# Tensor product in two chunks, convolution with an unsummed vector part, one operand of VectorE's products in PSUM

## The chip, the cores and the metric

The kernel is one program on one core of a Trainium2 chip. The metric is the device time of one execution in microseconds (us). The times shown below are of three executions; the profile is of a further one, whose own time is given beside its span.

## The reference, cut to what matters

A graph network on 12,500 nodes with 32 features and 200,000 edges (src, dst), four layers, each of which normalizes x and adds its result to x. The first averages over neighbours three times (and beside it a small edge network computes 256 weights per edge, which the last layer uses), the third is attention. The change touches the second and the fourth:

```python
# layer 2, tensor product: 9 edge numbers (1 + 3 + 5) with the 32 = 8 + 8*3 features of the source node,
# six couplings (le, ln, lo) with fixed tables CG and weights W, summed over edges into dst
for n, (le, ln, lo) in enumerate(COMBOS):
    msg_lo += einsum("ea,eib,abc,io->eoc", sh_le, node_ln[src], CG[n], W[n])
out = segment_sum(msg, dst)
# layer 4, convolution: s (8) and v (8x3) of the source, y0 and y1 (3) of the edge,
# four 8x8 weight blocks per edge, w = MLP(edge features)
m0 = w_a @ (s * y0) + w_d @ (v . y1) * C110
m1 = (w_b @ s) * y1 + w_c @ (v * y0)
out = ALPHA * segment_sum(cat(m0, m1), dst) + self_interaction(h)
```

## The kernel before, in words

Nodes lie on 128 partitions, edges in 522 supersteps of 384 edges (S = 522, 3 edges per partition, T = 3), sorted by dst. All six edge passes (three of propagation, the tensor product, attention, the convolution) walk these supersteps in one sweep. A loop turn has six supersteps (U = 6, so 87 turns; attention takes nine) and each engine has its own program for it: `tp_turn` and `cv_turn` are defined for DVE, SP, ACT and PE, and `back(here, before, u, k)` names the superstep k places behind place u, so that an engine works on a superstep k places after the one that is current. Semaphores alone tie the engines together.

In every pass GpSimd (POOL) issues three indirect gathers per superstep (`gather`, L1037, the DMA itself at L1048), one of 128 rows of the node table for each j, into one of six slots of `rows`. SP loads the edges' indices (`load_idx`, three supersteps per load, L867) and their numbers. ACT makes for every superstep a one-hot matrix of 384 edges by a window of 64 nodes (`make_onehot`: three Square at L1085, one Relu at L1090). PE multiplies messages by one-hot into PSUM, the sum over edges. DVE adds the window to `acc` (`add_window`, L450), at a column that it reads into a register first.

**Tensor product.** DVE forms the outer product of 32 features and 9 edge numbers, 864 elements per partition, in one instruction (`multiply`, L541) into one of two slots of `prod`. PE scatters it in three chunks of 96 columns (L1340), ACT copies the three sums from PSUM (L1138), and PE folds them with `w_fold`, three chunks of 96x32 (L1330), to the 32 outputs. POOL may refill a slot of `rows` once `prod_ready` says that it is multiplied.

**Convolution.** SP loads `sh` (4 numbers per edge, L1014) and `w_in` (256 weights per edge, 384 KB per superstep, L1016) once `msg_ready` of the slot's last use has come. ACT writes 40 columns of `source` (L1228, and three at L1230). DVE runs one superstep behind: `cv_products` (L803 for 576 elements, then three of 192 at L808), `cv_source` (L786) for the next superstep, `cv_sums` (L816, 1152 elements reduced to 144), `cv_source_dots` (L794), `cv_scale` (L822), `add_window`. PE scatters 72 columns (`CVM`, L1446), and after the sweep `cv_fold` brings the 72 sums to 32 (L1466). DVE reads the six columns of a turn in one go (`lagging_columns`, with a range check for each, L432); in the tensor product it reads each by itself. POOL waits for `msg_ready`.

In the order of DVE's convolution:

```python
products(u-1); source(u); sums(u-1); source_dots(u); scale(u-1); add_window(u-4)
```

## Time and profile before

| what | value |
|---|---|
| median of 3 runs | 13044.49 us (13035.8 to 13058.94) |
| profiled execution, its own time | 13014.94 us |
| its span, first to last instruction | 13013.1 us |
| busy share PE, DVE, ACT, POOL | 59%, 39%, 41%, 69% |
| tensor product, first to last gather issued | 6166.3 to 8209.0 us |
| convolution, first to last gather issued | 10633.7 to 12845.3 us |

The busy share of an engine is an average over six passes with different limits, so it says little by itself; a pass is read on its own, from windows of time. A POOL instruction of the gathers is the making of its descriptors; the DMA lands later. "idle <-X" gives the idle time ahead of an instruction and what ended it; "issue" is idle time with no visible release. A matmul of 32-bit numbers stands as two records, so the nine of a scatter are 18. PEclk is the granted share of TensorE's full clock.

### The profile page before, as it was taken

The numbers are of one execution on the slowest core, as the hardware profiler recorded it, in microseconds if no ns is written. First come the engines' busy times: TensorE is split into PE (matmuls) and PEld (weight loads), VectorE is DVE, ScalarE is ACT, GpSimd is POOL, SyncE is SP. The second block draws the span as 40 slices with busy tenths as digits, with TensorE's granted clock in tenths as the row PEclk, the third lists the DMA queues.
The fourth block names the chain that finished last, engine by engine and source line by source line (L and its number), as shares of the span: only waits on it lengthen the run. The fifth ranks groups of instructions, "written<-read, shape, count | busy, mean of one in ns | idle before, by whom it ended". The sixth has DMA issues, their size and how long they took to land.

```text
span 13013.1 us, 215818 instructions
## 1 busy us (share of the span) xinstructions
PE 7629.6 (59%) x36858; PEld 5704.2 (44%) x36858; DVE 5104.6 (39%) x13242; ACT 5397.7 (41%) x18359; POOL 9040.3 (69%) x9404
## 2 busy tenths in 40 slices
PE   4666666666666666665999999755555542222225
PEld 2333334333334333334999999644444431111114
DVE  2111111111111111112333333466666668888884
ACT  3333332333333333332333333265665544444442
POOL 6777775777776777775777777377777747666673
PEclk9999999999999999999999999999999975555555
DMA  2222222333332222221111111244444424444442
GB/s 58 53 53 53 53 53 46 53 53 53 53 53 47 53 53 53 53 53 42 17 17 17 17 16 17 54 108 106 106 106 105 106 66 105 105 107 105 105 106 56
DMA packets 1580345, 825.74 MB, mean 63 GB/s; under 512 B 1037408, under 2 KB 1483974, under 8 KB 1579269
## 3 DMA queue, kind: packets, MB, share of 16 engines
q1 hardware_dynamic: 1279621, 593.61, 18.5%
q0 software_dynamic: 300672, 231.52, 11.6%
q8 instruction: 23, 0.38, 0.0%
q14 instruction: 29, 0.24, 0.0%
HBM read 598.58 MB, written 225.35 MB: 63 GB/s over the span
## 4 chain that ended last, share of the span: by engine, by line
POOL 27%; issue 22%; DVE 19%; PE 16%; DMA 7%; DVEq 5%; ACT 2%; POOLq 1%; ACTq 0%; SPq 0%
POOL rows L1048 27%; PE psum L1277 5%; DMA rows<-tab,idx 5%; DVE msg L816 4%; DVE arena L808 4%; PE psum L1298 3%; PE psum L1268 3%; PE psum L1252 2%; DVEq L432 2%; DMA rows<-tab_tp,idx 2%; DVE arena L656 1%; PE psum L1390 1%; DVEq L439 1%; DVE score L647 1%; DVE arena L633 1%
## 5 line engine op out<-in xcount | busy, mean ns | idle before, releaser
L1048 POOL DMA_INDIRECT rows<-tab,idx x4698 | 4437.9, 945 | 1608.8 <-issue 1515.2
L1085 ACT ACTIVATE dist<-iota,rel 128x64 f32<-128x64 f32 (+1 forms) x9396 | 2647.6, 345 | 426.8 <-DVE off L414 236.4
L1298 PE MATMUL psum<-onehot,rows 128*33 128x64 f32 x9396 | 1324.9, 312 | 2301.8 <-DMA rows<-tab,idx 1407.4
L1298 PEld LDWEIGHTS psum<-onehot,rows 128*33 128x33 f32 x9396 | 959.8, 167 | 3172.4 <-issue 3047.4
L1048 POOL DMA_INDIRECT rows<-tab_cv,idx x1566 | 1549.3, 989 | 813.1 <-issue 377.5
L1048 POOL DMA_INDIRECT arena<-tab_kv,idx x1566 | 1482.2, 946 | 791.7 <-issue 484.7
L450 DVE TENSOR_TENSOR acc<-acc,psum 33x64 f32 (+2 forms) x2610 | 555.4, 213 | 3705.5 <-PE psum L1298 3686.5
L1048 POOL DMA_INDIRECT rows<-tab_tp,idx x1566 | 1566.7, 1000 | 576.1 <-issue 440.1
L1090 ACT ACTIVATE onehot<-dist,one 128x192 f32<-128x192 f32 (+1 forms) x3132 | 1507.2, 481 | 756.3 <-PE psum L1446 446.1
L1340 PE MATMUL psum<-onehot,arena 128*96 128x64 f32 x9396 | 1641.0, 371 | 79.3 <-DVE arena L541 78.2
L1112 ACT ACTIVATE arena<-psum,b 64x384 f32<-64x384 f32 x522 | 300.6, 576 | 3248.6 <-PE psum L1268 3248.6
L1340 PEld LDWEIGHTS psum<-onehot,arena 128*96 128x96 f32 x9396 | 1543.3, 278 | 172.9 <-issue 132.2
L1446 PE MATMUL psum<-onehot,msg 128*72 128x64 f32 x3132 | 512.3, 336 | 1759.2 <-DVE acc L450 1586.6
L1277 PE MATMUL psum<-w,arena 65*128 65x256 f32 x3132 | 1528.8, 661 | 0.0
L1446 PEld LDWEIGHTS psum<-onehot,msg 128*72 128x72 f32 x3132 | 414.7, 233 | 1856.8 <-DVE acc L450 1675.7
L541 DVE TENSOR_TENSOR arena<-rows,sh 128x864 f32<-128x864 f32 x522 | 561.9, 1076 | 1398.5 <-DMA rows<-tab_tp,idx 1344.4
L1277 PEld LDWEIGHTS psum<-w,arena 65*128 65x128 f32 x3132 | 965.2, 328 | 274.7 <-issue 87.1
L497 DVE COPY arena<-psum 128x768 f32<-128x768 f32 x522 | 500.0, 958 | 1333.9 <-PE psum L1277 1333.9
L1268 PE MATMUL psum<-arena,w 32*64 32x384 f32 x1044 | 802.0, 869 | 73.8 <-DMA arena<-in_feat 46.2
L1408 PE MATMUL psum<-msg,onehot 128*128 128x41 f32 x3132 | 750.0, 408 | 1.6 <-DVE msg L678 1.0
L1408 PEld LDWEIGHTS psum<-msg,onehot 128*128 128x128 f32 x3132 | 722.2, 331 | 20.6 <-DVE acc L708 1.1
L816 DVE TENSOR_REDUCE msg<-arena 128x144 f32<-128x1152 f32 x522 | 702.9, 1347 | 0.0
(193 smaller groups left out, 7200.9 us busy)
## 6 DMA issues: line engine op xcount, KB each, us to landing
tab_w<-arena SPq DMA_DIRECT2D x522, 384.0 KB
arena<-tab_w SPq DMA_DIRECT2D x522, 384.0 KB, 3.2
arena<-tab_dst SPq DMA_DIRECT2D x522, 192.0 KB
rows<-tab,idx POOLq DMA_INDIRECT x4698
arena<-in_feat SPq DMA_DIRECT2D x522, 48.0 KB
rows<-tab_tp,idx POOLq DMA_INDIRECT x1566, 2.4
arena<-tab_kv,idx POOLq DMA_INDIRECT x1566
rows<-tab_cv,idx POOLq DMA_INDIRECT x1566
```

What stands on the lines that cost most here:

```text
L450: V.tensor_tensor(window, window, psum[0:k, bank + u % 2, 0:W], ALU.add).then_inc(p["agg_free"], 1)
L541: V.tensor_tensor(prod[:, u % 2, :, :].rearrange("p t (j f) -> p t j f", j=SHK), rows[:, u, :, 0:D].unsqueeze(2).to_broadcast([P, T, SHK, D]),
L816: V.tensor_reduce(cv_msg[:, u, :, 0:48], products.rearrange("p t (q i) -> p t q i", i=DH), AX, ALU.add).then_inc(cv["prod_step"], 1)
L1048: pool.indirect_dma_start(into[:, u, j, 0:width], None, source[:, :], bass.IndirectOffsetOnAxis(ap=idx[:, u, j:j + 1], axis=0)).then_inc(p ...
L1085: ins = A.activation(dist[:, j * width:(j + 1) * width], iota[:, 0:width], ACT.Square, bias=rel[:, bass.ds(it * ring + u, 1), j])
L1090: A.activation(into, dist[:, 0:T * width].rearrange("p (t n) -> p t n", t=T), ACT.Relu, bias=one[:, 0:1], scale=-1.0).then_inc(p["onehot_s ...
L1268: M.matmul(psum[0:MLP, 2 + 5 * (u // C), 0:ST], w1[:, :], feat[:, u:u + C, :].rearrange("p a e -> p (a e)"), start=True, stop=True).then_i ...
L1277: ins = M.matmul(psum[:, 3 + 2 * (u // C) + a // 2, a % 2 * 256:(a % 2 + 1) * 256], hidden[:, u + a, :], w2[:, :], start=True, stop=True)
L1298: ins = M.matmul(psum[0:D + 1, u % 2, 0:W], rows[:, u, j, 0:D + 1], onehot[:, u, j, :], start=(j == 0), stop=(j == T - 1))
L1340: ins = M.matmul(psum[0:96, s % 2, c * W:(c + 1) * W], prod[:, s % 2, j, c * 96:(c + 1) * 96], onehot[:, s, j, :], start=(j == 0), stop=(j ...
L1408: ins = M.matmul(psum[:, 5 + r, 0:ATM], at_onehot[:, r, j, :], at_msg[:, u, j, :], start=(j == 0), stop=(j == T - 1))
L1446: ins = M.matmul(psum[0:CVM, 5 + s % 2, 0:W], cv_msg[:, s, j, :], onehot[:, s, j, :], start=(j == 0), stop=(j == T - 1))
```

## The change

`prod` gets 2 chunks of 128 columns instead of 3 of 96: the first four edge numbers times all 32 features, the other five times the 24 vector features alone (the scalar ones have no coupling there), and 8 columns of zero; it has three slots, and the product is two instructions. `w_fold` is 128x2x32. The weights of the three matrix chunks are built accordingly before the first pass. ACT copies `sh` to PSUM (`tp_sh`, three banks) and DVE takes it from there.

In the convolution the vector part (v * y0 times w_c, 192 products) is no longer summed over i by DVE: its products go into the message, which becomes 240 (+16 of zero) columns in two chunks of 128, PE scatters them, ACT copies the sums, and a matmul with `cv_fold` per superstep folds them into 32 columns. ACT writes the vector operand (rows times y0, spread over the outputs) and `sh` to PSUM. `w_in` and the gathers' slots are free after the second product. The order of the weight blocks in `w2` is changed to match, the range checks of `lagging_columns` are left out, and the tensor product uses it too. The diff, cut to its core and with up to eight columns of indentation less; most of the lines that go are left out, as they stand in the kernel above:

```diff
-CVM = 72
+CVM = 240
+CVP = 256
...
+prod = part(LN + 4638, C * T * 2 * P).rearrange("p (a t k) -> p a t k", a=C, t=T)
+fold_in = part(LN + 6942, 4 * W).rearrange("p (a n) -> p a n", a=2)
...
+products = part(LN + 4608, T * 192).rearrange("p (t k) -> p t k", t=T)
+cv_msg = part(LN + 5184, C * T * CVP).rearrange("p (r t k) -> p r t k", r=C, t=T)
+src_t = part(LN + 7488, T * DH * 3).rearrange("p (t k) -> p t k", t=T)
...
+tp_sh = psum[:, 4:4 + C, 0:T * SHK].rearrange("p r (t k) -> p r t k", t=T)
+operands = psum[:, 0:4, :].rearrange("p (r a) k -> p r (a k)", r=2)[:, :, 0:768].rearrange(
+    "p r (t k) -> p r t k", t=T)
+vectors, source, cv_sh = operands[:, :, :, 0:192], operands[:, :, :, 192:216], operands[:, :, :, 216:220]
...
     def lagging_columns(here, before, column, lag, ring, largest):
+        if not before and lag == ring:
+            return [None] * ring
         at_first, n, skip = (before[1] * ring + ring - lag, ring, 0) if before else (here[1] * ring, ring - lag, lag)
         _, found = nc.values_load_multi_w_load_instructions(
...
+            column[0:1, bass.ds(at_first, n)], engines=[mybir.EngineType.DVE], min_val=0, max_val=largest,
+            skip_runtime_bounds_check_because="the columns are clamped to the accumulator where they are written")
...
     def multiply(itg, it, u):
         g = number(itg, u)
         dve.wait_ge(tp["gathered"][u], (itg + 1) * 16 * T)
...
+        dve.wait_ge(tp["sh_copied"], g + 1 + U)
+        dve.wait_ge(tp["scattered"], g - 2 + U)
+        V.tensor_tensor(prod[:, u % C, :, 0:P].rearrange("p t (j f) -> p t j f", j=4),
+                        rows[:, u, :, 0:D].unsqueeze(2).to_broadcast([P, T, 4, D]),
+                        tp_sh[:, u % C, :, 0:4].unsqueeze(3).to_broadcast([P, T, 4, D]), ALU.mult)
+        V.tensor_tensor(prod[:, u % C, :, P:248].rearrange("p t (j f) -> p t j f", j=5),
+                        rows[:, u, :, DH:D].unsqueeze(2).to_broadcast([P, T, 5, D - DH]),
+                        tp_sh[:, u % C, :, 4:SHK].unsqueeze(3).to_broadcast([P, T, 5, D - DH]),
                         ALU.mult).then_inc(tp["prod_ready"], 1)
     def tp_turn(here, before):
+        columns = lagging_columns(here, before, off, 5, U, NP)
         for u in range(U):
...
+            if a := back(here, before, u, 1):
                 multiply(*a)
...
+            if a := back(here, before, u, 5):
+                add_window(tp, D, "folded", 2, (2, 3), *a, columns[u])
     windowed(tp, tp_turn)
...
     def cv_source(itg, it, u):
...
+        g, r = number(itg, u), u % 2
+        dve.wait_ge(cv["scaled"], g + 1)
         dve.wait_ge(cv["source_step"], g * 2 + 1)
+        V.tensor_tensor(source[:, r, :, DH:2 * DH], rows[:, u, :, 0:DH],
+                        cv_sh[:, r, :, 0:1].to_broadcast([P, T, DH]), ALU.mult)
         V.tensor_tensor(src_t[:, :, :].rearrange("p t (i m) -> p t i m", m=3),
                         rows[:, u, :, DH:D].rearrange("p t (i m) -> p t i m", m=3),
...
+                        cv_sh[:, r, :, 1:4].unsqueeze(2).to_broadcast([P, T, DH, 3]),
                         ALU.mult).then_inc(cv["source_step"], 1)
+    def cv_vector_products(itg, it, u):
+        g = number(itg, u)
+        dve.wait_ge(cv["scattered"], g + 1 + U - C)
+        V.tensor_tensor(cv_msg[:, u % C, :, 0:192].rearrange("p t (m x) -> p t m x", m=3),
+                        w_in[:, u, :, 192:256].unsqueeze(2).to_broadcast([P, T, 3, 64]),
+                        vectors[:, u % 2, :, :].rearrange("p t (m x) -> p t m x", m=3),
+                        ALU.mult).then_inc(cv["prod_step"], 1)
     def cv_source_dots(itg, it, u):
...
+        dve.wait_ge(cv["source_step"], number(itg, u) * 2 + 2)
+        V.tensor_reduce(source[:, u % 2, :, 0:DH], src_t[:, :, :].rearrange("p t (i m) -> p t i m", m=3),
                         AX, ALU.add).then_inc(cv["source_step"], 1)
...
+    def cv_scalar_products(itg, it, u):
         g = number(itg, u)
         dve.wait_ge(cv["source_step"], g * 2 + 3)
...
+        dve.wait_ge(cv["summed"], g + 1)
+        V.tensor_tensor(products[:, :, :].rearrange("p t (o q) -> p t o q", o=DH),
+                        w_in[:, u, :, 0:192].rearrange("p t (o q) -> p t o q", o=DH),
+                        source[:, u % 2, :, :].unsqueeze(2).to_broadcast([P, T, DH, 24]),
+                        ALU.mult).then_inc(cv["prod_step"], 1)
...
     def cv_sums(itg, it, u):
...
+        dve.wait_ge(cv["prod_step"], 2 * number(itg, u) + 2 + 2 * U)
+        V.tensor_reduce(cv_msg[:, u % C, :, 192:216], products[:, :, :].rearrange("p t (q i) -> p t q i", i=DH),
+                        AX, ALU.add).then_inc(cv["summed"], 1)
...
     def cv_scale(itg, it, u):
...
+        dve.wait_ge(cv["summed"], number(itg, u) + 2)
+        scalars = cv_msg[:, u % C, :, 192:216].rearrange("p t (o g) -> p t o g", o=DH)
+        V.tensor_tensor(cv_msg[:, u % C, :, 216:CVM].rearrange("p t (o m) -> p t o m", m=3),
+                        scalars[:, :, :, 2].unsqueeze(3).to_broadcast([P, T, DH, 3]),
                         sh[:, u, :, 1:4].unsqueeze(2).to_broadcast([P, T, DH, 3]),
                         ALU.mult).then_inc(cv["msg_ready"], 1)
...
     def cv_turn(here, before):
...
+        columns = lagging_columns(here, before, off, 6, U, NP)
         for u in range(U):
...
+            last, second, sixth = (back(here, before, u, k) for k in (1, 2, 6))
             if last:
...
+                cv_source(*last)
+                cv_vector_products(*last)
+                cv_source_dots(*last)
+            if second:
+                cv_sums(*second)
+            if sixth:
+                add_window(cv, D, "folded", 2, (4, 7), *sixth, columns[u])
+            if second:
+                cv_scale(*second)
             if last:
...
+                cv_scalar_products(*last)
...
+                sp.wait_ge(tp["sh_copied"], number(a[0], u) + 1)
                 sp.dma_start(sh[:, u, :, :], t["sh"][bass.ds(a[1] * U + u, 1)].rearrange("a p t k -> (a p) t k")
                              ).then_inc(tp["sh_loaded"][u], 16)
...
                 s = a[1] * U + u
+                sp.wait_ge(cv["prod_step"], 2 * number(a[0], u) + 2)
+                sp.dma_start(w_in[:, u, :, :], tab_w[bass.ds(s, 1)].rearrange("a p t k -> (a p) t k")
+                             ).then_inc(cv["edge_loaded"][u], 16)
                 sp.wait_ge(cv["msg_ready"], number(a[0], u) + 1)
                 sp.dma_start(sh[:, u, :, 0:4], t["attr4"][bass.ds(s, 1)].rearrange("a p t k -> (a p) t k")
...
                              ).then_inc(cv["edge_loaded"][u], 16)
...
+    gather(tp, tab_tp, D, rows, lambda itg, u: (tp["prod_ready"], number(itg, u) + 1))
...
+    gather(cv, tab_cv, D, rows, lambda itg, u: (cv["prod_step"], 2 * number(itg, u) + 2))
...
         for u in range(U):
...
+            if a := back(here, before, u, 3):
                 g, slot = number(a[0], a[2]), a[2]
                 act.wait_ge(tp["scattered"], g + 1 + U)
                 act.wait_ge(tp["folded"], g + 1)
...
+                A.activation(fold_in[:, slot % 2, :], psum[:, slot % 2, 0:2 * W],
                              ACT.Copy).then_inc(tp["fold_copied"], 1)
+            if a := back(here, before, u, 0):
+                act.wait_ge(tp["sh_loaded"][u], (a[0] + 1) * 16)
+                act.wait_ge(tp["prod_ready"], number(a[0], u) + 1 + U - C)
+                A.activation(tp_sh[:, u % C, :, :], sh[:, u, :, :], ACT.Copy).then_inc(tp["sh_copied"], 1)
+                make_onehot(tp, *a, U, 0, W, onehot[:, u, :, :])
...
     def cv_turn(here, before):
         for u in range(U):
+            if a := back(here, before, u, 4):
+                g, s = number(a[0], a[2]), a[2]
+                act.wait_ge(cv["scattered"], g + 1 + U)
+                act.wait_ge(cv["folded"], g + 1)
+                A.activation(cv_fold_in[:, s % 2, :], psum[:, 5 + s % 2, 0:2 * W], ACT.Copy
+                             ).then_inc(cv["fold_copied"], 1)
             if a := back(here, before, u, 0):
...
+                g, s = number(a[0], a[2]), a[2]
                 act.wait_ge(cv["gathered"][s], (a[0] + 1) * 16 * T)
                 act.wait_ge(cv["edge_loaded"][s], (a[0] + 1) * 32)
...
+                act.wait_ge(cv["prod_step"], 2 * (g - 2) + 2 + 2 * U)
+                A.activation(cv_sh[:, s % 2, :, :], sh[:, s, :, 0:4], ACT.Copy)
+                A.activation(source[:, s % 2, :, 2 * DH:3 * DH], rows[:, s, :, 0:DH], ACT.Copy)
                 for j in range(T):
...
+                    ins = A.activation(vectors[:, s % 2, j, :].rearrange("p (m o i) -> p m o i", m=3, o=DH),
+                                       rows[:, s, j, DH:D].rearrange("p (i m) -> p m i", m=3).unsqueeze(2)
+                                       .to_broadcast([P, 3, DH, DH]), ACT.Copy, scale=sh[:, s, j, 0:1])
                 ins.then_inc(cv["scaled"], 1)
+                make_onehot(cv, *a, U, 0, W, onehot[:, u, :, :])
     act.sem_inc(cv["onehot_step"], 1)
...
     def tp_turn(here, before):
         for u in range(U):
...
+            if a := back(here, before, u, 4):
...
+                for c in range(2):
                     ins = M.matmul(psum[0:D, 2 + s % 2, 0:W], w_fold[:, c, :],
...
                 ins.then_inc(tp["folded"], 1)
...
+            if a := back(here, before, u, 2):
                 g, s = number(a[0], a[2]), a[2]
                 pe.wait_ge(tp["onehot_step"], 2 * g + 3)
                 pe.wait_ge(tp["prod_ready"], g + 1 + U)
                 pe.wait_ge(tp["fold_copied"], g + 1)
...
+                for c in range(2):
                     for j in range(T):
...
+                        ins = M.matmul(psum[:, s % 2, c * W:(c + 1) * W], prod[:, s % C, j, c * P:(c + 1) * P],
                                        onehot[:, s, j, :], start=(j == 0), stop=(j == T - 1))
                 ins.then_inc(tp["scattered"], 1)
...
                 g, s = number(a[0], a[2]), a[2]
                 pe.wait_ge(cv["msg_ready"], g + 1 + U)
                 pe.wait_ge(cv["onehot_step"], 2 * g + 3)
+                pe.wait_ge(cv["fold_copied"], g + 1)
+                for c in range(2):
+                    for j in range(T):
+                        ins = M.matmul(psum[:, 5 + s % 2, c * W:(c + 1) * W], cv_msg[:, s % C, j, c * P:(c + 1) * P],
+                                       onehot[:, s, j, :], start=(j == 0), stop=(j == T - 1))
+                ins.then_inc(cv["scattered"], 1)
+            if a := back(here, before, u, 5):
+                g, s = number(a[0], a[2]), a[2]
+                pe.wait_ge(cv["fold_copied"], g + 3)
                 pe.wait_ge(cv["agg_free"], g + 1)
...
+                for c in range(2):
+                    ins = M.matmul(psum[0:D, 4 + 3 * (s % 2), 0:W], cv_fold[:, c, :],
+                                   cv_fold_in[:, s % 2, c * W:(c + 1) * W], start=(c == 0), stop=(c == 1))
+                ins.then_inc(cv["folded"], 1)
```

## Rows read from the trace of the kernel before

**Rows 1.** The page's first line.

```profile
span 13013.1 us, 215818 instructions
```

**Rows 2.** Busy time by stretch (PE, PEld, DVE, ACT, POOL, clock, DMA, GB/s): tensor product, convolution.

```profile
6166.00:8219.00 2053.00, 2016.20 (x12528) 1861.36 (x12528) 647.06 (x1046) 790.03 (x2610) 1566.69 (x1566) 1.00 0.15 17
10634.00:12870.00 2236.00, 512.47 (x3133) 414.79 (x3134) 1887.48 (x4700) 1050.22 (x4176) 1548.96 (x1566) 0.50 0.45 105
```

**Rows 3.** POOL's timeline in a propagation pass: one gather, and the 18th after it.

```profile
3000.07 0.94 POOL L1048 DMA_INDIRECT rows<-tab,idx  x1 [0.30 <-issue]
...
3022.52 0.94 POOL L1048 DMA_INDIRECT rows<-tab,idx  x1 [0.30 <-issue]
```

**Rows 4.** The gathers: groups (busy, mean ns, idle before), then min/median/max, first and last start.

```profile
L1048 POOL DMA_INDIRECT rows<-tab_tp,idx x1566 | 1566.7, 1000 | 576.1 <-issue 440.1 <-DVEq L534 99.2 <-DMA idx<-in_src 18.9
L1048 POOL DMA_INDIRECT rows<-tab_cv,idx x1566 | 1549.3, 989 | 813.1 <-issue 377.5 <-DVE msg L822 161.5 <-DVEq L779 149.9
...
L1048 POOL DMA_INDIRECT rows<-tab_tp,idx x1566: 940/944/1830, 6166.3 to 8209.0; - x196
...
L1048 POOL DMA_INDIRECT rows<-tab_cv,idx x1566: 938/944/1530, 10633.7 to 12845.3; - x196
```

**Rows 5.** Timeline in the tensor product (start, us, engine; idle before in brackets).

```profile
7024.48 1.06 DVE L541 TENSOR_TENSOR arena<-rows,sh 128x864 f32<-128x864 f32 x1 [2.39 <-DMA rows<-tab_tp,idx]
7024.52 1.83 POOL L1048 DMA_INDIRECT rows<-tab_tp,idx  x1 [0.30 <-issue]
...
7026.02 0.85 PE L1330 MATMUL psum<-arena,w_fold 96*32 96x64 f32 x6
...
7026.80 3.14 PE L1340 MATMUL psum<-onehot,arena 128*96 128x64 f32 x18
...
7029.87 0.85 PE L1330 MATMUL psum<-arena,w_fold 96*32 96x64 f32 x6
```

**Rows 6.** Timeline of DVE in the convolution, across the start of a loop turn.

```profile
11502.05 0.76 DVE L803 TENSOR_TENSOR arena<-arena 128x576 f32<-128x576 f32 x1
11502.73 1.07 DVE L808 TENSOR_TENSOR arena<-arena 128x192 f32<-128x192 f32 x3
11503.71 0.23 DVE L786 TENSOR_TENSOR arena<-rows,sh 128x72 f32<-128x72 f32 x1
11503.85 1.35 DVE L816 TENSOR_REDUCE msg<-arena 128x144 f32<-128x1152 f32 x1
11505.12 0.22 DVE L794 TENSOR_REDUCE arena<-arena 128x24 f32<-128x72 f32 x1
11505.25 0.22 DVE L822 TENSOR_TENSOR msg<-msg,sh 128x72 f32<-128x72 f32 x1
11505.41 0.22 DVE L450 TENSOR_TENSOR acc<-acc,psum 72x64 f32 x1
11508.78 0.76 DVE L803 TENSOR_TENSOR arena<-arena 128x576 f32<-128x576 f32 x1 [3.15 <-issue]
```

**Rows 7.** A product of DVE with one operand in PSUM, in attention.

```profile
L641 DVE TENSOR_TENSOR arena<-psum,arena 128x288 f32<-128x288 f32 x522 | 239.0, 458 | 38.4 <-DMA arena<-tab_kv,idx 0.7
```

**Rows 8.** PE's timeline at half clock: 72 columns of weights, and 128.

```profile
11505.68 0.98 PE L1446 MATMUL psum<-onehot,msg 128*72 128x64 f32 x6 [2.66 <-DVE acc L450]
...
12874.07 0.63 PE L1464 MATMUL psum<-si_w,ht 32*128 32x32 f32 x2
```

**Rows 9.** Groups of PE by shape: busy, mean ns of one.

```profile
L1446 PE MATMUL psum<-onehot,msg 128*72 128x64 f32 x3132 | 512.3, 336 | 1759.2 <-DVE acc L450 1586.6 <-issue 121.0 <-DVE msg L822 51.6
L1464 PE MATMUL psum<-si_w,ht 32*128 32x32 f32 x196 | 61.9, 407 | 0.0
```

**Rows 10.** Timeline of ACT in the convolution.

```profile
11506.21 0.73 ACT L1230 ACTIVATE arena<-rows,sh 128x32 f32<-128x32 f32 x3
11506.84 0.81 ACT L1085 ACTIVATE dist<-iota,rel 128x64 f32<-128x64 f32 x3
11507.77 0.45 ACT L1090 ACTIVATE onehot<-dist,one 128x192 f32<-128x192 f32 x1
```

194 lines of the change are left out of this document (64 added, 130 removed).

## The prediction

> **What bounds the kernel now.** I read the page first, then the busy time by stretch, then in each of the two changed passes who waits for whom and the timeline. The span is 13013.1 us [rows 1], and the execution took 13014.94 us; the median of the runs shown is 13044.49, 29.5 above it. The sum below is a difference of times within the profiled execution, and I carry it over to the median unchanged.
>
> The pace that no change of DVE or PE can beat is that of the gathers. In a propagation pass POOL starts 18 gathers, six supersteps, in 22.45 us [rows 3]: 1.247 us each (0.944 of work, 0.30 between two), 3.742 per superstep. At that pace the 1565 intervals of a pass last 1952 us.
>
> Tensor product: from first to last gather 2042.7 us [rows 4], 3.914 per superstep, 0.17 above the gathers' own pace. Two things hold it there. PE is busy 2016 of 2053 us [rows 2]; its cycle is 3.85 us from one fold to the next [rows 5], 18 records of scatter starting 0.78 after the fold's start and lasting 3.07, without a hole. And POOL's gathers, 944 ns by the median, have a mean of 1000 [rows 4]: one that started 0.04 us after DVE's product of two SBUF operands took 1.83 us and ended 0.81 after that product did [rows 5]. POOL shows almost no wait for anyone. Its issue gaps (440.1) and its work (1566.7) fill the 2042.7 but for some 20 of waits for indices.
>
> Convolution: 2211.6 us [rows 4], 4.24 per superstep. DVE is busy 1887 of 2236 us, PE 512 at half clock (1.2 GHz), ACT 1050 [rows 2]. DVE's instructions of a superstep take 4.07 us by their durations and, since they overlap by some 0.06 each, follow at about 3.65; at the start of each of 87 turns DVE stands still for 3.15 us while it reads the six columns [rows 6]. 6 x 3.65 + 3.15 = 25.05 per turn, x 87 = 2179: that is the pass. POOL waits for `msg_ready` 161.5 us [rows 4], and its mean is 989.
>
> **The change, part by part.** *Scatter and fold of the tensor product (PE).* 18 records with 96 columns start every 3.07/18 = 0.171 us. Now there are 12 with 128 columns. At half clock 128 columns start every 0.63 - 0.407 = 0.223 [rows 8, 9]; scaled by columns from the 96 it is 0.227. 12 x 0.227 = 2.72. The fold drops from 6 records to 4, 0.78 x 4/6 = 0.52. So PE needs 3.25 us instead of 3.85, under 3.742. Bounds: scaled by the records alone (no dearer for more columns) 2.57; with 15% on the 128 columns 3.66. Even this lies under the gathers' pace.
>
> *The product of the tensor product (DVE).* 864 elements took 1.06 us. Products take 0.155 + n x 1.045 ns per element by the 576 in 0.76 and the 864 in 1.06 [rows 5, 6], and 288 elements with one operand in PSUM took 0.458 [rows 7], which is the same line (0.456): an operand in PSUM is not dearer. 384 and 360 elements are 0.56 + 0.53 = 1.09 us, +0.03, beside a cycle of 3.74. What goes is the stretched gather. 1566 x (1.000 - 0.944) = 88 us, as much as the pass can give in all (2042.7 - 1952 = 91); PE's cover and POOL's stretch are the same time seen twice, so I count it once: **-85**, between 0 and -91.
>
> The Trainium skill, SBUF - State Buffer, has as its single rule that the port pair which VectorE and GpSimd share is an exclusive lock, and that VectorE takes it with two SBUF inputs. By that rule `sh` in PSUM takes all big products off the lock and the gathers come back to their median. The stretched gather agrees; a gather that starts just ahead of the product is not stretched, and whether PE alone would have brought the 85 us no row here shows.
>
> *New waits in the tensor product.* ACT copies `sh` (27 numbers, at most the 0.30 us of a write of 32 [rows 10]) ahead of each one-hot, and its copy of the sums comes three places late; ACT is busy 790 of 2053 us [rows 2], so 522 x 0.3 = 157 us more lie beside the rest. Queued behind its wait for `scattered` is the one-hot that PE needs only two places later. DVE's reading of the columns stands still up to 3.15 us per turn, which now hits `multiply`; three slots of `prod` let PE go on (two scatters, 6 us). POOL asks for a slot six supersteps back, 22 us. SP's load of `sh` waits for ACT's copy, earlier than before. 0 us, and with the cover gone 87 x 3.15 less PE's spare 0.49 x 522: about +20.
>
> *Convolution, DVE.* Goes: three products at L808 and half of L816. Comes: one product of 576 for the vector part (0.76) and 24 elements for y0 (0.18). The sums reduce 576 elements instead of 1152, 0.15 + 576 x 1.04 ns = 0.75. So: 0.18 + 0.23 + 0.76 + 0.22 + 0.75 + 0.22 + 0.22 + 0.76 = 3.34 by durations, 2.9 by overlap of eight. Reading of columns: 3.15 per turn at most (less without the range checks), 0.53 per superstep. DVE: 3.4 us, at most 3.87 if nothing overlaps. The first is under the gathers' 3.742, by little; the second is not.
>
> *Convolution, PE.* 12 records of 128 columns, 2.7 us, plus a fold of four, 0.52, plus the switch: 3.25 instead of 0.98. Today it is idle for most of the pass. The 72 columns start every (0.98 - 0.336)/5 = 0.129 at half clock [rows 8, 9], in line with columns (0.223 x 72/128 = 0.125), so the clock does not matter for this shape.
>
> *Convolution, ACT.* Three writes of 192 elements instead of 32. One of 32 starts every 0.215 [rows 10]; from 64 elements (0.81 for three) the slope is under 1 ns per element, so 0.36 each, 1.15 for three against 0.73. The small copies into PSUM 0.25, the copy of the sums 0.3 (128 elements, between one write of 32, 0.73 - 2 x 0.215 = 0.30, and the Relu over 192, 0.45). With the one-hot's 1.38 [rows 10] it is 3.0 us per superstep. No row shows ACT writing to PSUM; taken as SBUF, at worst half as much again on its five writes, 3.7.
>
> *Convolution, waits.* ACT waits for the second product two supersteps back before it overwrites its slot of two in PSUM: DVE then has its next turn's operands already, and 1.5 us of writes run beside DVE's 2.9. Behind that wait on ACT stands the one-hot, which PE needs three places later. PE's scatter waits for `cv_scale`, which now comes two places late; the ring of three messages lets DVE go on meanwhile. SP issues the 384 KB of weights first, after the second product, and only then waits for `msg_ready`; both lie four supersteps ahead of use. POOL's slot is free earlier than before. The two-place lags lengthen the drain, but DVE is no longer a ring behind at the last gather, which today costs 24.7 us (12870 - 12845.3): about -10.
>
> So the convolution comes down to the gathers: 2211.6 - 1952 = 260. Of that I leave 25 for the small product with two SBUF operands that stays (`cv_scale`, 0.22) and for waits for indices: **-235**, and -10 for the drain. Memsets, the setup and the last matmul are under 3 us.
>
> Sum: -85 - 235 - 10 = -330, a profiled time of 12685 and a median of **12715 us**.
>
> **The rivals.** (A) The tensor product keeps its time, because PE at 3.66 plus the late copies still sets the pace, or the gathers stay stretched for another reason. For it: PE has no hole now. Against: a third of the weight loads go. 12715 + 75 = 12790. (B) The convolution stays engine-bound: DVE at 3.4 to 3.87, PE at 3.25 and ACT at 3.0 to 3.7 are three chains near 3.74 that wait for one another, and with 0.3 us of hand-over lost the superstep takes 4.0 instead of 3.75. Loss 0.25 x 522 = 130: 12845. (C) Slower: TensorE in the convolution. The pass is granted half clock, as PE has 2.7 us idle ahead of each scatter [rows 2, 8]. If the 12 scatters of 128 columns with 64 moving cost twice 0.227 there, PE needs 5.45 + 1.0 = 6.45 us per superstep, x 522 = 3370: +1160 against before, less 85, so 14120. It decides from a superstep of 4.24 + (85 + 10)/522 = 4.42 us on. Against it are the rows at half clock above, and that PE, busy 85%, may be granted the full clock as in the tensor product.
>
> The Trainium skill, TensorE: Matmul & The Clock Gate, Part 2, says that a stream of matmuls starts every N/1.2 ns when cold and at half of that warm. By it a scatter bound by its moving columns would double, which is rival C. By the same page's figure for LDWEIGHTS (columns/1.2, clock not named) it would not, and the 0.129 us at half clock agrees with that.
>
> (D) The change doesn't do what it says: the gathers are stretched by something else and DVE still waits, within 0.2% of before.
>
> **How the numbers follow.** A difference of 0.2%, 26 us, is about what a measurement of this kernel can tell from none. Forecast 0.66, A 0.12, B 0.15, C 0.05, D 0.02. Faster: 0.66 + 0.12 + 0.15 = 0.93; same 0.02; slower 0.05. The range begins at the full reach of both passes (-91 - 260 - 12 = -363, 12681, less 6 for the runs' scatter), 12675, and goes to B's 12845. It leaves out C, D and what goes beyond B.
>
> **What would show it.** Right: gathers in both passes at a mean of 944 to 955 ns and 3.75 us per superstep; first to last gather 1955 to 1985 us in each; DVE busy about 1.7 ms of the convolution's 1.96, PE some 1.75; no gather of 1.8 us. Wrong: POOL waiting for `prod_step` or `prod_ready`, DVE waiting for ACT's `scaled` or PE's `scattered`, 12 scatter records in more than 3.1 us, or the ACT writes to PSUM above 0.6 us each.

## The result, and the profile after

The changed kernel takes 12661.81 us (median of 4 runs, 12636.53 to 12662.78), the kernel before 13043.07 in runs on the same chip: the ratio is 0.9701, with a 95% interval of 0.9685 to 0.9718. It is faster, as forecast (12715), and by 13 us more than the range allowed (12675 at its low end). The profiled execution is the fastest of the four (the other three took 12661.52 to 12662.78); its span is 12634.7 us against 13013.1 [rows 1], 378.4 less. The forecast was -330.

The span can be cut at the first and last gather of each pass, with the starts in [rows 4] and those of the changed kernel:

```profile
L1069 POOL DMA_INDIRECT rows<-tab_cv,idx x1566 | 1479.4, 945 | 626.6 <-issue 430.0 <-DVEq L797 149.8 <-DVE arena L829 28.6
L1069 POOL DMA_INDIRECT rows<-tab_tp,idx x1566 | 1477.9, 944 | 576.0 <-issue 453.4 <-DVEq L547 99.1 <-DVE arena L557 18.0
...
L1069 POOL DMA_INDIRECT rows<-tab_cv,idx x1566: 940/944/1394, 10542.4 to 12497.8; - x196
```

The two long lines are groups (busy time, mean ns of one, idle before); the short one has min/median/max, and the first and last start. In the tensor product the first gather starts at 6164.7 and the last at 8118.5. The longest gather of either pass, 1.394 us, is its second one; no other is over 1.02 us.

| stretch, us | before | after | difference | forecast |
|---|---|---|---|---|
| up to the tensor product's first gather | 6166.3 | 6164.7 | -1.6 | 0 |
| tensor product, first to last gather | 2042.7 | 1953.8 | -88.9 | -85 |
| between the passes, attention among it | 2424.7 | 2423.9 | -0.8 | 0 |
| convolution, first to last gather | 2211.6 | 1955.4 | -256.2 | -235 |
| last gather to last window add | 24.3 | 16.5 | -7.8 | -10 |
| the output part behind it | 143.3 | 120.2 | -23.1 | under 3 |

(The last window add itself, 0.2 us, stands in neither of the last two rows.)

Both passes now stand within 4 us of the 1952 us that the gathers' own pace allows, and the gathers' mean is their median of 944 ns. The busy time by stretch (PE, PEld, DVE, ACT, POOL, clock, DMA, GB/s), to be read beside [rows 2]:

```profile
6166.00:8130.00 1964.00, 1757.21 (x8356) 1582.92 (x8356) 582.48 (x1568) 831.12 (x3132) 1476.91 (x1565) 1.00 0.15 17
10520.00:12520.00 2000.00, 1757.22 (x8376) 1586.71 (x8376) 1454.46 (x4187) 1549.54 (x5223) 1479.40 (x1566) 0.50 0.51 118
```

TensorE went from 512 to 1757 us in the convolution and it costs nothing, since a superstep of its work (3.32 us, shown further down) lies under the gathers' 3.742 us. The granted clock is 1.00 in the one pass and 0.50 in the other, and the busy time per record is the same 210 ns in both (1757.2/8356, 1757.2/8376).

VectorE's timeline in the convolution, one superstep, beside [rows 6]:

```profile
11001.01 0.19 DVE L803 TENSOR_TENSOR psum<-rows,psum 128x24 f32<-128x24 f32 x1 [0.45 <-ACT psum L1263]
11001.11 0.22 DVE L805 TENSOR_TENSOR arena<-rows,psum 128x72 f32<-128x72 f32 x1
11001.25 0.74 DVE L814 TENSOR_TENSOR arena<-arena,psum 128x576 f32<-128x576 f32 x1
11001.91 0.23 DVE L821 TENSOR_REDUCE psum<-arena 128x24 f32<-128x72 f32 x1
11002.05 0.74 DVE L836 TENSOR_REDUCE arena<-arena 128x72 f32<-128x576 f32 x1
11002.71 0.20 DVE L461 TENSOR_TENSOR acc<-acc,psum 32x64 f32 x1
11002.83 0.22 DVE L842 TENSOR_TENSOR arena<-arena,sh 128x72 f32<-128x72 f32 x1
11002.99 0.76 DVE L829 TENSOR_TENSOR arena<-arena,psum 128x576 f32<-128x576 f32 x1
11004.00 0.19 DVE L803 TENSOR_TENSOR psum<-rows,psum 128x24 f32<-128x24 f32 x1 [0.26 <-ACT psum L1263]
```

Less the 0.26 of waiting, a superstep is 2.73 us of VectorE, where it was 3.59 by starts over the whole pass (the forecast had 3.65). The once-a-turn stop for reading columns is still there, but shorter: 1.46 us at 11042.71 in place of 3.15 or more. That stop turned out to matter.

### The profile page after: what moved, and what is told of

It is laid out like the page before. It is cut to its first block, busy times and chain, and to the rows that moved or that the text cites. A ratio compares the mean times of both kernels' runs of the same rounds, so it can differ in the third digit from the quotient of the medians.

```text
span 12634.7 us, 220183 instructions
## 1 busy us (share of the span) xinstructions
PE 8586.6 (68%) x37904; PEld 6577.9 (52%) x37904; DVE 4590.0 (36%) x13246; ACT 5935.9 (47%) x19925; POOL 8880.9 (70%) x9404
## 4 chain that ended last, share of the span: by engine, by line
POOL 34%; issue 24%; PE 16%; DVE 10%; DMA 8%; DVEq 3%; ACT 3%; POOLq 1%; ACTq 0%; SPq 0%
POOL rows L1069 34%; PE psum L1314 5%; DMA rows<-tab,idx 5%; PE psum L1335 3%; PE psum L1305 3%; DMA rows<-tab_cv,idx 3%; PE psum L1289 2%; DVE arena L673 1%; PE psum L1426 1%; DVEq L450 1%; ACT psum L1263 1%; DVE score L664 1%; DVE arena L650 1%; DVE merge L723 1%; DVE arena L680 1%
## 5 line engine op out<-in xcount | busy, mean ns | idle before, releaser
L1069 POOL DMA_INDIRECT rows<-tab_cv,idx x1566 | 1479.4, 945 | 626.6 <-issue 430.0
L461 DVE TENSOR_TENSOR acc<-acc,psum 33x64 f32 (+1 forms) x2610 | 544.8, 209 | 3684.3 <-PE psum L1335 3674.4
L1069 POOL DMA_INDIRECT rows<-tab_tp,idx x1566 | 1477.9, 944 | 576.0 <-issue 453.4
L1484 PE MATMUL psum<-onehot,arena 128*128 128x64 f32 x6264 | 1471.9, 425 | 256.0 <-DVE arena L842 254.5
L1484 PEld LDWEIGHTS psum<-onehot,arena 128*128 128x128 f32 x6264 | 1375.3, 329 | 364.1 <-issue 224.1
L1377 PE MATMUL psum<-onehot,arena 128*128 128x64 f32 x6264 | 1474.1, 426 | 51.0 <-DVE arena L557 51.0
L1377 PEld LDWEIGHTS psum<-onehot,arena 128*128 128x128 f32 x6264 | 1376.0, 329 | 140.0 <-issue 137.7
L554 DVE TENSOR_TENSOR arena<-rows,psum 128x384 f32<-128x384 f32 x522 | 289.7, 555 | 1376.5 <-DMA rows<-tab_tp,idx 1369.6
L1263 ACT ACTIVATE psum<-rows,sh 128x192 f32<-128x192 f32 x1566 | 725.1, 504 | 0.0
```

The costliest lines, as they stand in the source:

```text
L461: V.tensor_tensor(window, window, psum[0:k, banks[u % 2], 0:W], ALU.add).then_inc(p["agg_free"], 1)
L1069: pool.indirect_dma_start(into[:, u, j, 0:width], None, source[:, :], bass.IndirectOffsetOnAxis(ap=idx[:, u, j:j + 1], axis=0)).then_inc(p ...
L1263: ins = A.activation(vectors[:, s % 2, j, :].rearrange("p (m o i) -> p m o i", m=3, o=DH), rows[:, s, j, DH:D].rearrange("p (i m) -> p m i ...
L1377: ins = M.matmul(psum[:, s % 2, c * W:(c + 1) * W], prod[:, s % C, j, c * P:(c + 1) * P], onehot[:, s, j, :], start=(j == 0), stop=(j == T ...
L1484: ins = M.matmul(psum[:, 5 + s % 2, c * W:(c + 1) * W], cv_msg[:, s % C, j, c * P:(c + 1) * P], onehot[:, s, j, :], start=(j == 0), stop=( ...
```

## The experiments

"Stretch" is the time from the first to the last gather of a pass, read from the profiled run. The experiments ran on four chips; the kernel before took 13021 to 13023 us on three of them. All ratios are to the kernel before on the same chip. The changed kernel itself was not run again on these chips. Two runs that alter it without effect on the stretches (the checks put back, one more product) took 12640.4 and 12640.6 us on two of them; a total of the changed kernel's kind is better set beside these than beside 12661.81.

### The tensor product: PSUM and chunks apart

Changed kernel, `sh` read from SBUF, still two chunks:

```
-                tp_sh[:, u % C, :, 0:4].unsqueeze(3)...
+                sh[:, u, :, 0:4].unsqueeze(3)...
```

> The kernel after, but in the tensor product VectorE's products take the edge numbers from SBUF again (two SBUF operands, two chunks, 12 scatter records). Theory port: what stretched the gathers before was the product with two SBUF operands, and TensorE's shorter cycle alone cannot help: mean gather 985 to 1000 ns, the pass (first to last gather) 2020 to 2045 us, total about 12720 to 12750. Rival TensorE: the pass was set by TensorE's 3.85 us cycle and stretched gathers were only time POOL had to spare: pass stays within 10 us of 1954 and the total near 12662.

And the other half, the kernel before (three chunks, one product of 864) with `sh` copied to PSUM by ScalarE:

```
-                sh[:, u, :, :].unsqueeze(3).to_broadcast([P, T, SHK, D]),
+                tp_sh[:, u % C, :, :].unsqueeze(3).to_broadcast([P, T, SHK, D]),
```

> The kernel before, whose only change is that ScalarE copies the tensor product's edge numbers to PSUM and VectorE takes them from there: three chunks, 18 scatter records. Theory port: gathers return to a mean of 944 to 950 ns, but TensorE's cycle of 3.85 us then shows as POOL waiting for prod_ready: pass 2008 to 2015 us, some 30 less than 2042.7, total near 13012. Rival TensorE: 2043 as before. If the 18 records are not the bound once the gathers are free: 1954.

The first took 12676.0 us (ratio 0.9733, 0.9717 to 0.9749), its tensor product stretch 1992.8 us; the second 12981.61 us (0.9967, 0.9954 to 0.9979), stretch 1991.3. So each half alone takes the pass from 2042.7 to some 1992, and both together to 1953.8. The first number is itself uncertain: three kernels further down leave this pass as it was, and it took 2025.3, 2030.2 and 2040.4 us in them, so a half is worth 33 to 51 us. Neither theory of the first run holds as put: its stretch lies between the two. None of the second's holds either, and 1991.3 lies 17 us below the range of the nearest (2008 to 2015). The gathers of the first run, as a group and with min/median/max, and then the group of the second:

```profile
L1070 POOL DMA_INDIRECT rows<-tab_tp,idx x1566 | 1516.9, 969 | 576.3 <-issue 456.8 <-DVEq L547 99.4 <-DVE arena L557 14.0
L1070 POOL DMA_INDIRECT rows<-tab_tp,idx x1566: 940/944/1390, 6165.9 to 8158.7; - x196
```

```profile
L1050 POOL DMA_INDIRECT rows<-tab_tp,idx x1566 | 1481.5, 946 | 610.0 <-issue 451.0 <-DVEq L536 99.2 <-DVE arena L543 54.6
```

With the operand in SBUF the gathers are stretched (969 ns; 25 x 1566 = 39 us, which is the whole distance from 1953.8). With it in PSUM and three chunks they are not (946), and POOL waits 54.6 us for slots instead: TensorE's cycle now sets the pace. From fold to fold it is 3.85 us all through the pass, 2003.8 us from the first to the last. The gathers' stretch is 12.5 us shorter, since GpSimd gets ahead of TensorE before it has to wait for a slot: its last gather starts 26.0 us before the last fold (8.6 in the kernel before). The expectation left this out. The kernel before had both limits, the gathers' only just ahead: 3.91 us a superstep (2042.7/522) against 3.85. Two chunks help the SBUF form too, and not through TensorE. In the kernel before, 106 gathers last over 1.05 us, the longest 1.83; in the first run it is 111, but the longest held one lasts 1.33 (the 1.39 of its row is the second gather of the pass, as in the changed kernel). The product is split into 384 and 360 elements, so as many gathers are held as before, for at most 0.56 us of product instead of 1.06. That thread is taken up below.

### The convolution: operands of the changed kernel back in SBUF

```
-        operands = psum[:, 0:4, :]...[:, :, 0:768]...
+        operands = part(LN + 7560, 2 * 768)...
```

> The kernel after, with the convolution's operands (the vector operand, source and its edge numbers, written by ScalarE) in SBUF instead of PSUM. Theory port: two big products and one small one of VectorE per superstep again have two SBUF operands, gathers are stretched to a mean of 985 to 1050 ns, the pass rises from 1955 to 2000 to 2120 us. Rival work: the gain of the convolution is VectorE's shorter work alone: pass within 10 us of 1955, total near 12662.

12899.89 us (0.9903, 0.9887 to 0.992); stretch 2210.2 us, the kernel before's to within 2 us.

```profile
L1068 POOL DMA_INDIRECT rows<-tab_cv,idx x1566 | 1734.0, 1107 | 626.9 <-issue 462.5 <-DVEq L796 149.7 <-DMA idx<-in_src 9.4
```

1107 against 945 ns a gather, 0.162 x 1566 = 254 us, all of the loss. VectorE isn't short of time here: over the pass it waits 742 us for ScalarE's writes, and ScalarE waits 565 us for the rows. The timeline shows how a gather is held:

```profile
11360.30 0.76 DVE L828 TENSOR_TENSOR arena<-arena 128x576 f32<-128x576 f32 x1
...
11360.43 1.45 POOL L1068 DMA_INDIRECT rows<-tab_cv,idx  x1 [0.31 <-issue]
...
11362.07 0.75 DVE L813 TENSOR_TENSOR arena<-arena 128x576 f32<-128x576 f32 x1
11362.19 1.46 POOL L1068 DMA_INDIRECT rows<-tab_cv,idx  x1 [0.30 <-issue]
```

Both gathers start 0.12 to 0.13 us after the start of a product with two SBUF operands and end 0.82 to 0.83 after its end (11361.88 - 11361.06; 11363.65 - 11362.82). The same end is found in the whole pass: apart from one at its start, 601 gathers last over 1.05 us, and each ends 0.81 to 0.83 us after such a product.

This run had one more thing in it. Its granted clock was 0.50 from the first slice to the last, where all the other profiles have full clock up to the convolution. The tensor product's row:

```profile
6166.00:8130.00 1964.00, 1744.92 (x8296) 1572.12 (x8296) 590.31 (x1559) 828.69 (x3123) 1477.64 (x1562) 0.50 0.15 17
```

Again 210 ns per record (1744.9/8296), at half clock, and no group of matmuls of 190 records or more has a mean over 1 ns from its mean in the changed kernel's profile. The matmuls of this kernel don't follow the granted clock.

### The kernel before, with one edit at a time

If the unsummed vector part with its operands in SBUF gains nothing, is it the unsummed vector part that brings the gain? Three kernels keep the summed form (three products, a sum of 1152 elements, 72 columns of message). The first leaves out only the range checks of the column reading:

```
                 _, found = nc.values_load_multi_w_load_instructions(
                     column[0:1, bass.ds(at_first, n)], engines=[mybir.EngineType.DVE], min_val=0, max_val=largest,
+                    skip_runtime_bounds_check_because="...")
```

> Kernel before, with only the range checks left out of the convolution's reading of window columns; all operands stay in SBUF. The trace of before has 3.4 us of issue on VectorE at L803 once a turn, the changed kernel about 1.4 at its place. Theory 1 (VectorE's chain sets the pass before): about 2.0 us a turn goes, 87 turns, 174 us, and the stretch of gathers falls from 2211 to about 2040 us. Theory 2 (the lock between gathers and two-operand SBUF instructions sets it): the gathers, which waited for VectorE before, run into it instead, their mean rises from 989 ns toward the 1107 ns of the changed kernel with its operands in SBUF, and the stretch stays above 2150 us.

The second moves only the source values into PSUM (and lets VectorE's write into them wait for ScalarE's):

```
-        source = part(LN + 5760, U * T * 48)...
+        source = [psum[:, k, 0:T * 48].rearrange("p (t f) -> p t f", t=T) for k in (0, 1, 2, 3, 4, 7)]
```

> Kernel before, with the convolution's source values alone in PSUM (one bank for each of the six slots), so that the four products at L803 and L808 keep their shapes and only one operand moves. The three summed vector products, the sum of 1152 elements and the range-checked reading of columns stay. Theory 1 (VectorE's own work and column reading set the pass before: 6 supersteps of 3.65 us and 3.4 us of reading in a turn, 25.3 us, 87 turns): gathers get shorter (mean 989 ns toward 945 to 960), but GpSimd waits longer instead, and the stretch from first to last gather stays between 2150 and 2211 us. Theory 2 (it is the two SBUF operands that lengthen the gathers, and nothing else): the stretch falls below 2020 us. Floor by the gathers' pace 1955.

The third has both:

> Kernel before, with both edits: the source values in PSUM and the range checks left out, the vector part still summed (sum of 1152 elements, three products). Theory 1 (VectorE's chain, then the lock): a turn is 6 x 3.65 + 1.4 = 23.3 us, so the stretch is about 2030 us with gathers of 945 to 960 ns and some waiting of GpSimd for VectorE. Theory 2 (the unsummed vector part is needed for nothing): it falls to the floor, 1955 to 1970 us. Theory 3 (PSUM brings nothing without the shorter sum): above 2100 us.

| kernel | time, us | ratio (95%) | stretch, us | mean gather, ns |
|---|---|---|---|---|
| before | 13020.87 | 1 | 2211.6 | 989 |
| checks left out | 12864.21 | 0.9876 (0.986 to 0.9893) | 2069.2 | 986 |
| source in PSUM | 12889.41 | 0.9904 (0.9888 to 0.9921) | 2102.4 | 944 |
| both | 12750.6 | 0.9794 (0.9778 to 0.9811) | 1960.8 | 945 |
| changed kernel | 12661.81 | 0.9701 (0.9685 to 0.9718) | 1955.4 | 945 |

The two stretches and means of the first and last rows, and the last row's time and ratio, are those of the result above. The stretch with both edits is 5 us from that of the changed kernel; most of the 112 us between their profiled spans is the tensor product (76) and the output part (23), which it has as before. **The unsummed vector part isn't needed for the convolution's gain once the checks are out**; the edit of one argument in the column reading, which the forecast had in half a sentence, is worth 142 us alone. The mean of the first kernel's gathers did not rise, against theory 2, but its stretch is 29 us over the 2040 of theory 1: VectorE now also waits 115 us for ScalarE, which waits for the rows. The second kernel's 2102 fits neither of its theories: it lies under the 2150 to 2211 of the one and over the 2020 of the other. VectorE's timeline with both edits, across the start of a turn:

```profile
11302.66 0.75 DVE L805 TENSOR_TENSOR arena<-arena,psum 128x576 f32<-128x576 f32 x1
11303.33 0.88 DVE L810 TENSOR_TENSOR arena<-arena,psum 128x192 f32<-128x192 f32 x3
11304.13 0.23 DVE L787 TENSOR_TENSOR arena<-rows,sh 128x72 f32<-128x72 f32 x1
11304.27 1.35 DVE L818 TENSOR_REDUCE msg<-arena 128x144 f32<-128x1152 f32 x1
11305.53 0.23 DVE L796 TENSOR_REDUCE psum<-arena 128x24 f32<-128x72 f32 x1
11305.67 0.23 DVE L824 TENSOR_TENSOR msg<-msg,sh 128x72 f32<-128x72 f32 x1
11305.83 0.22 DVE L451 TENSOR_TENSOR acc<-acc,psum 72x64 f32 x1
11307.53 0.75 DVE L805 TENSOR_TENSOR arena<-arena,psum 128x576 f32<-128x576 f32 x1 [1.48 <-issue]
```

The stop is 1.48 us where it was 3.15 [rows 6], or 3.40 on average (295.7 us over 87 turns, in the second row below), and the three products take 0.88 where they took 1.07. The groups of the kernel before, and then the one with both edits, have 413 and 347 ns for the same shapes, with the strided operand read from PSUM:

```profile
L808 DVE TENSOR_TENSOR arena<-arena 128x192 f32<-128x192 f32 x1566 | 557.9, 413 | 0.0
L803 DVE TENSOR_TENSOR arena<-arena 128x576 f32<-128x576 f32 x522 | 395.8, 758 | 330.2 <-issue 295.7 <-ACT arena L1230 3.7 <-DVE msg L822 0.4
```

```profile
L810 DVE TENSOR_TENSOR arena<-arena,psum 128x192 f32<-128x192 f32 x1566 | 457.7, 347 | 0.0
```

So PSUM does two things here, it frees the gathers and it shortens this chain by 0.19 us, 99 us over 522 supersteps, about what the second kernel gained (109), where the freed gathers brought nothing since VectorE set the pace. Theory 1 of the third kernel (2030) missed these 0.19 us; less 99 it is under the 1955 of the gathers, and so they set the pace.

The changed kernel with the checks put back:

> Changed kernel, with the range checks put back into the reading of columns, in the tensor product and the convolution. Theory 1 (VectorE has about 0.8 us a superstep over, 4.8 us a turn, against 2 us more of reading): hidden, each stretch of gathers grows by at most 15 us (1954 and 1955 before). Theory 2 (the reading holds a whole turn of VectorE, and with it what the gathers wait for): up to 2 us a turn, 87 turns, so up to 174 us in each of the two passes.

12640.38 us (0.9709, 0.9693 to 0.9725), the convolution's stretch 1955.3: nothing. The same edit is worth 142 us where VectorE sets the pace and 0 where it doesn't, as theory 1 had it. Beside the second kernel of the table this run shows what the unsummed part is worth: with the source in PSUM and the checks in, the summed form takes 2102.4 us and the unsummed one 1955.3. So VectorE's turn had to become shorter, and either way was enough, the unsummed part or the reading without checks; the changed kernel has both.

### How much of VectorE's time is free now

The changed kernel with the vector product issued twice, the extra result going to spare columns; then with the sums issued twice as well:

```
+                V.tensor_tensor(spare[:, u % C, :, :]..., w_in[...192:256]..., vectors[...]..., ALU.mult)
+                V.tensor_reduce(spare[:, u % C, :, 0:24], products[...]..., AX, ALU.add)
```

> Changed kernel, with the vector product of the convolution issued a second time, its result to spare columns, 0.67 us more of VectorE a superstep. VectorE's idle time at L803 was 0.98 us a superstep (513 us over 515 supersteps). Theory 1 (that idle time is all free, and only the gathers' pace of 3.742 us counts): the stretch of gathers stays below 1975 us. Theory 2 (VectorE and ScalarE take turns in a loop through the operand's two slots, so VectorE's idle time isn't free): each superstep grows, up to 0.67 us x 522 = 350 us, and the stretch goes over 2050 us.

> Changed kernel, with both the vector product and the sums of the convolution issued twice, 1.34 us more of VectorE a superstep. By starts in the trace of the changed kernel VectorE has 2.75 us of work a superstep, so 4.1 us with both, above 3.742, and 0.24 us of column reading on top: 4.33 x 522 = 2260 us for the stretch of gathers. Below 2000 us would mean that VectorE isn't what would bind next; between 2100 and 2300 it is.

One more: 12640.56 us (0.9714, 0.9692 to 0.9736), stretch 1955.3. Two more: 12865.49 us (0.9887, 0.9864 to 0.9909), stretch 2170.2, 4.157 per superstep. VectorE's idle time is free up to the gathers' pace, and beyond it VectorE binds (in the second it idles only at the stop, once a turn); ScalarE's hand-over through two slots costs nothing. The second was estimated at 2.73 + 1.34 + 0.24 for the columns = 4.31, so it measured 0.15 under the estimate.

### What holds a gather: the lock or one instruction

With all operands in SBUF the summed form (checks left out) had gathers of 986 ns, the unsummed form 1107. Two kernels ask why. First, only the vector part's operand in SBUF:

```
-        vectors, source, cv_sh = operands[:, :, :, 0:192], ...
+        vectors = part(LN + 7560, 2 * T * 192)...
```

> Changed kernel, with only the vector part's operand of the convolution in SBUF (the source values and edge values stay in PSUM): of the two long products only L814 reads SBUF twice. Theory 1 (each product with two operands in SBUF holds a gather up while it runs; all of them together cost 163 ns a gather, mean 1107 against 944): this one carries about half, so the mean is 1000 to 1050 ns and the stretch of gathers 2040 to 2120 us. Theory 2 (it is the product that runs when the gathers start, here only the other one): the mean stays below 960 ns and the stretch below 1980 us. Theory 3 (ScalarE's writes to SBUF cost the time, not VectorE's reads): the stretch is again at 2200 us, since ScalarE writes 576 of its 672 elements to SBUF.

12725.4 us (0.9778, 0.9755 to 0.98); mean 1001 ns, stretch 2043.7: a third of the loss, theory 1. ScalarE's writes to SBUF are not what costs.

Second, all operands in SBUF, but each product of 576 elements issued as three of 192:

```
+                for m in range(3):
+                    ins = V.tensor_tensor(cv_msg[:, u % C, :, 64 * m:64 * m + 64], w_in[:, u, :, 192:256],
+                                          vectors[:, u % 2, :, 64 * m:64 * m + 64], ALU.mult)
```

> Changed kernel with the convolution's operands in SBUF (as in the run where its stretch of gathers was 2210 us and their mean 1107 ns), and each of its two long products of 576 elements split into three of 192. Theory 1 (a gather that starts while a product with two SBUF operands runs is held until the end of that one instruction, and ends 0.82 us after it): a held gather lasts at most about 1.2 us instead of 1.5, the mean falls to 1000 to 1050 ns and the stretch to 2040 to 2120 us, as with the three short products of the kernel before. Theory 2 (it is held until VectorE's whole row of such products is over, or by their share of the time, which grows by a third through the split): mean 1107 ns or more, the stretch at 2200 us or above.

```profile
L1069 POOL DMA_INDIRECT rows<-tab_cv,idx x1566 | 1535.7, 981 | 626.7 <-issue 440.7 <-DVEq L796 149.8 <-DVE arena L829 31.7
L1069 POOL DMA_INDIRECT rows<-tab_cv,idx x1566: 940/945/1403, 10544.8 to 12556.6; - x196
```

The mean falls from 1107 to 981 ns and the stretch from 2210.2 to 2011.8 us, although VectorE now spends more time on such products (1.8 us a superstep against 1.5). Theory 1 holds in its mechanism; its ranges (1000 to 1050 ns, 2040 to 2120 us) lay too high. A gather waits for the rest of the one instruction that it meets, and most get through before the next of the row: of 261 gathers of over 1.05 us behind the start of the pass, 246 end 0.82 us after a product that was running when they started and 14 after the next of the row, which began 0.10 to 0.11 us after them. The kernel took 12696.32 us; on that chip the kernel before took 13182.32, 1.2% more than on the others, for a reason that was not looked into, so its ratio (0.9635, 0.9619 to 0.9651) isn't set beside the other ratios.

The Trainium skill, SBUF — State Buffer, Who interferes with whom, has the shared port pair as an exclusive lock, and a VectorE instruction with two SBUF inputs as in conflict with a GpSimd instruction that reads SBUF. Its list of terms (Terms) has the pair held for the full instruction. The runs agree in both, if a gather counts as such an instruction (it takes its indices from SBUF): 1107 ns with all operands in SBUF against 945 with the long ones in PSUM, and 981 with the same work in shorter instructions. They show the hold in one direction only. In the run with all operands in SBUF, 521 of the 1044 long products started while a gather ran, and they lasted 0.75 and 0.76 us by their two lines, no longer than the others (0.76 and 0.77).

### The output part

The changed kernel with the last product over 72 rows of the accumulator, as before, and then over 64 (the rows beyond 32 set to zero ahead of the pass):

```
-                        ins = M.matmul(here, acc[0:D, 4 * (c - 1) + j:NP:NB], ident[0:D, 0:D],
+                        ins = M.matmul(here, acc[0:72, 4 * (c - 1) + j:NP:NB], ident[0:72, 0:D],
```

> The kernel after, with the last matmul of the convolution's output over 72 rows of the accumulator (40 of them zero) instead of 32. Theory rows: the 23 us that the output part after the last window add became shorter (143 to 120) came from the 72 rows: span after the last window add back at 141 to 145 us, total +23. Rival: it came from something else (placement, the weights' order): unchanged within 3 us.

> Changed kernel, with the last product over 64 rows of the accumulator instead of 32 (72 rows cost 23 us more). Theory 1 (any step between two row counts costs the same in TensorE): about 23 us more after the last gather, 158 to 162 us. Theory 2 (only more than 64 rows cost): 135 to 140 us, as with 32 rows.

72 rows: 160.1 us after the last gather in place of 136.9; 12663.91 us (0.9725, 0.9709 to 0.9741). 64 rows: 162.3 us; 12666.38 us (0.9734, 0.9712 to 0.9756). The second ran on the chip where one more product took 12640.56, so its total is 26 us longer; the first, on another chip, is 23 over the same number. So both give the 23 us back, and theory 1 of the second holds: not the rows over 64 cost, but more rows than the 32 of the matmul beside it. TensorE's timeline, of the changed kernel and then with 64 rows:

```profile
12559.73 0.64 PE L1512 MATMUL psum<-ident,acc 32*128 32x32 f32 x2
12560.19 0.61 PE L1510 MATMUL psum<-si_w,ht 32*128 32x32 f32 x2
12560.62 0.64 PE L1512 MATMUL psum<-ident,acc 32*128 32x32 f32 x2
```

```profile
12560.28 0.63 PE L1510 MATMUL psum<-si_w,ht 32*128 32x32 f32 x2
12560.84 0.69 PE L1512 MATMUL psum<-ident,acc 64*128 64x32 f32 x2
12561.46 0.63 PE L1510 MATMUL psum<-si_w,ht 32*128 32x32 f32 x2
```

Start to start a pair of pairs takes 0.89 us in the first and 1.18 in the second; over 98 of them that is 28 us, of which 23 and 25 show in the time after the last gather. Behind both kinds of matmul the next one starts later, also behind the one whose rows were 32 all along (0.56 us in place of 0.43). Whether it is the switch between 32 and 64 rows, or that the second has more, wasn't told apart: a product of 64 rows in both places wasn't tried.

## Why the prediction was right or wrong

**The floor** was right: both passes came down to the gathers' pace, 1953.8 and 1955.4 us against 1952, and nothing beat it.

**Tensor product**, -85 forecast, -88.9 measured. VectorE's products took 0.555 and 0.523 us (0.56 and 0.53 forecast). TensorE's cycle was forecast at 3.25; in the convolution, which has the same one, it is 3.32:

```profile
11002.84 0.64 PE L1492 MATMUL psum<-msg,cv_fold 128*32 128x64 f32 x4
11003.41 2.82 PE L1484 MATMUL psum<-onehot,arena 128*128 128x64 f32 x12
11006.16 0.64 PE L1492 MATMUL psum<-msg,cv_fold 128*32 128x64 f32 x4
```

The question that the forecast left open, whether TensorE alone would have brought it, has its answer: no, each of the two edits alone brings some 50, or 33 by the shortest stretch of this pass as it was, and the two chunks alone bring theirs through the shorter products. Counting cover and stretch once was right, as both together bring 89 and not 100. The new waits at 0 were right: with the checks back in, this stretch is 1955.3. One reading was off without consequence: gaps and work leave 36 us of 2042.7, not 20, of which 18.9 end with the indices and 18.0 with VectorE, but these in pieces of 0.3 us, the usual gap.

**Convolution**, -235 forecast, -256.2 measured. The size failed at "Of that I leave 25 for the small product with two SBUF operands that stays (`cv_scale`, 0.22) and for waits for indices": the mean is 945 ns with `cv_scale` in place, so it stretches almost nothing, as a gather needs 0.82 us behind it and 0.22 + 0.82 is only 0.10 over the undisturbed 0.944. And POOL's idle time of 626.6 us is 149.8 ahead of the first gather and 0.305 before each of the others, which is its usual gap, so no wait for indices is left either. The mechanism held: VectorE's shorter work through the unsummed form, 3.65 to 2.9 in the forecast, brings the pass to the floor even with the checks in (1955.3 us against 2102.4 summed). But it was not the only way. The forecast treated the column reading as a cost that stays ("3.15 per turn at most (less without the range checks)", and it was no upper bound: it was 3.40 on average before), and the runs show the summed form at 1960.8 us once the checks are gone and the source is in PSUM. What the unsummed part with its 32 rows of accumulator brings beside the reading without checks is 5 us here and the 23 us of the output part, and it makes room on VectorE (one more product of 0.67 us is free).

**The engines' loads** were right in that all lie under 3.742: VectorE 2.73 + 0.24 by starts (3.4 forecast, at most 3.87), ScalarE 2.99 (3.0 forecast, though its terms add up to 3.08), TensorE 3.32 (3.25). Inside ScalarE's sum two terms were off in opposite senses: three writes of 192 elements to PSUM take 1.33 us (1.15 forecast), the small copies and the copy of the sums 0.37 (0.55 forecast). That PSUM might be dearer to write was unfounded: a write of 192 lasts 0.504 us there and 0.539 in SBUF, in the run with all operands in SBUF. The timeline of ScalarE:

```profile
11002.11 0.26 ACT L1253 ACTIVATE msg<-psum 128x128 f32<-128x128 f32 x1
11002.26 0.17 ACT L1260 ACTIVATE psum<-sh 128x12 f32<-128x12 f32 x1
11002.36 0.18 ACT L1261 ACTIVATE psum<-rows 128x24 f32<-128x24 f32 x1
11002.48 1.39 ACT L1263 ACTIVATE psum<-rows,sh 128x192 f32<-128x192 f32 x3
11003.81 0.82 ACT L1107 ACTIVATE dist<-iota,rel 128x64 f32<-128x64 f32 x3
```

**The drain**, -10 forecast, -7.8 measured.

**The last matmul** is the step that failed outright: "Memsets, the setup and the last matmul are under 3 us". It was -23.1, the shrinking of the accumulator's rows from 72 to 32, as the runs with 72 and 64 rows show. The row of the matmul beside it stood in the forecast [rows 8], used only for another shape; the 98 pairs were never multiplied out. The sum of the misses, -3.9 - 21.2 + 2.2 - 23.1 - 2.4 (the stretches forecast at 0) = -48.4, is the distance from -330 to -378.4. From the forecast median to the measured one it is 53; the other 4 are that the changed kernel's median lies 25 us above its profiled run, and not 29.5. The range's low end had the two passes at their full reach and 12 for the rest, so it ended 13 us short of the measured median; the 23 us of that one term would have covered it.

**The rivals.** A (TensorE or the stretch keeps the tensor product) and B (three chains near 3.74 hold each other up) did not come; the extra product shows that B's hand-over loss isn't there until VectorE's own work passes the pace. Of the signs named for "wrong", VectorE's waiting for ScalarE did appear (463 us in the convolution) and meant nothing, as VectorE had that time over. GpSimd's for VectorE came only in pieces of 0.3 us, its usual gap. Of the signs for "right", VectorE's busy time was 1.45 ms and not 1.7; the others came as named, within 1 us. C, TensorE at half clock needing twice the time, is ruled out: the granted clock stayed at 0.50 in the convolution with TensorE busy 88% of it, and a scatter record has 425 ns there and 426 in the tensor product at 1.00. Twelve took 2.75 us from the first start to the next fold, not 5.45. The Trainium skill, TensorE: Matmul & The Clock Gate, Part 2, has a cold stream start every N/1.2 ns and a warm one at half of that; here no duration changed between the two levels, so it didn't bear on these matmuls of 64 columns.
